# Scores moved into the graph stage, and expert weights split ahead of the second experts

### What is the reference?

```python
xn = layernorm(x)
# 32 graphs of 64 nodes, 8 heads; edge biases are scattered onto the scores
attn = einsum('bnhd,bmhd->bnmh', q, k) * scale
attn = attn.at[b_idx, loc_src, loc_dst].add(edge_attr @ We + be)
gnn = einsum('bnmh,bmhd->bnhd', softmax(attn), v) @ Wo + bo
mix = linear_attention(xn) @ w_out.T + b_out        # q / (q . sum k), context
x = x + gnn + mix
x = x + moe_A(layernorm(x))                         # hidden width 1024
xn = layernorm(x)
z = relu(concat([xn, mean over in-neighbours of xn]) @ w.T)
x = x + z + flow_attention(xn)
x = x + shared(x) + routed_B(x)                     # hidden width 256, b1, b2 per expert
```

### What was edited?

Attention projections: M (context times output weights) and the divided queries are stored as fp32, no longer split in halves.

```diff
-                for dst, part in ((G.mh_dram, Mh), (G.ml_dram, Ml)):
-                    sp.dma_start(dst, part...)
-                for s in range(max(0, 3 * b - 5), min(3 * b - 2, N_DEN)):
-                    sp.wait_ge(S.q_lo, s + 1 + BASE)
...
+                sp.dma_start(G.m_dram, M...)
+                for g in [g for g in range(N_TOK // D) if (g * DC + DC - 1) // 3 + 1 == b]:
+                    sp.wait_ge(S.d_used, g * DC + DC + BASE)
+                    for k in (2 * g, 2 * g + 1):
+                        sp.dma_start(G.q_dram[...], G.Q[:, :, k * BLK:(k + 1) * BLK]).then_inc(S.q_out, 16)
```

```diff
-                if g % 4:
-                    act.activation(row16[:, g % RING], far[:, g % 2], ACT.Relu, scale=-1.0, bias=1.0)
+                act.activation(row16[:, g % RING], far[:, g % 2], ACT.Relu, scale=-1.0, bias=1.0)
-                    if g % 4 == 0:
-                        dve.tensor_scalar(row16[:, n, i], number16[:, 0:P], rec[:, u, c + i, 8:9], None, ALU.is_equal)
...
+                if g % STEP == SCORED[-1] + 1:
+                    for r in range(2):
+                        act.activation(score[...][:, r], psM[r][:, 0:4 * GRAPH]..., ACT.Copy, scale=DH ** -0.5)
...
-                for i, (a, m) in enumerate(((mqh, Mh), (mqh, Ml), (mql, Mh))):
-                    mm = pe.matmul(psM[j][:, :], a[:, c, n], m[:, c], ...)
+                    pe.matmul(psM[0][:, :], G.ones[0:1, :], W.bsum[0:1, :], start=True, stop=False)
+                mm = pe.matmul(psM[0][:, :], mq[:, b % 2, c, j * P:(j + 1) * P], M[:, c], ...)
+            def scored(t, r):
+                for h in range(4):
+                    for i in range(2):
+                        mm = pe.matmul(psM[r][i * GRAPH:(i + 1) * GRAPH, ...], q[rows, b % 2, h, n], k[rows, b % 2, h, n])
...
-            sp.dma_start(G.adj_dram, adj[:, :]).then_inc(G.adj_out, 16)
-            store_mix(NT - 1)
```

```diff
+                sp.dma_start(score[:, t % 2], G.s_dram[:, n]).then_inc(score_in[t % 2], 16)
+                sp.dma_start(G.adj_dram[:, t * PIECE:(t + 1) * PIECE], G.adj[:, t * PIECE:(t + 1) * PIECE])
-                pool.tensor_tensor(G.X[:, t], G.X[:, t], W.bsum[:, :], ALU.add)
+                pool.tensor_tensor(a, a, score[:, t % 2], ALU.add).then_inc(S.score_added, 1)
-                for r in range(2):
-                    dve.scalar_tensor_tensor(out=heads[:, r], in0=psS..., scalar=DH ** -0.5, in1=bias[:, r], ...)
```

```diff
+            for t in range(NT):
+                sp.wait_ge(S.later_lo, t + 1 + BASE)
+                for i, half in enumerate((later_h, later_l)):
+                    sp.dma_start(split[t // EXPERTS][t % EXPERTS, :, i * 1024:(i + 1) * 1024], half[:, :])
+                if t + 1 < NT:
+                    load_later(t + 1)
+                if t + 2 < NT:
+                    load(t + 2)
...
+            def split_later(t):                  # ScalarE, after split(t)
+                act.wait_ge(S.later_in, t * 16 + 16 + BASE)
+                act.wait_ge(S.later_out, t * 32 + BASE)
+                act.activation(later_h[:, :], later[:, :], ACT.Copy).then_inc(S.later_hi, 1)
...
                 dve.scalar_tensor_tensor(out=token_tile(G.X, t), in0=z[:, u], ...)
+                dve.wait_ge(S.later_hi, t + 1 + BASE)
+                dve.tensor_tensor(later_l[:, :], later[:, :], later_h[:, :], ALU.subtract).then_inc(S.later_lo, 1)
```

```diff
+            def first_weights(g):
+                    if g >= 2:
+                        pool.wait_ge(S.hid_done, (g - 1) * FC + BASE)
+                        pool.wait_ge(S.gelu_done, (g - 1) * FC + BASE)
+                    gather(E.w1[g % 2][:, :].bitcast(F32), G.bw1_dram, G.wnew[:, g:g + 1], w1_in[g % 2], **bound)
+            def second_weights(g):
+                    if g >= 2:
+                        pool.wait_ge(S.y_ready, (g - 1) * 2 + BASE)
+                    gather(E.w2[g % 2][:, :].bitcast(F32), G.bw2_dram, G.wnew[:, g:g + 1], w2_in[g % 2], **bound)
...
+                    dve.tensor_tensor(y[:, u, j], psY[j][:, :], E.w2[u][:, TAIL:TAIL + D].bitcast(F32), ALU.add)
```

```diff
+            for t in range(NT):
+                if t >= RING:
+                    pool.wait_ge(x_ready, t - RING + 1 + BASE)
+                for k in range(TOPK):
+                    pool.indirect_dma_start(out=y[:, t % RING, k], ..., in_=G.ys_dram,
+                        in_offset=bass.IndirectOffsetOnAxis(ap=G.place[:, k * NT + t:k * NT + t + 1], axis=0))
```

More of the change, by code:

```diff
@@ L56 @@
 SLOTS = NST * SLOT_TILE
+W1ROW = 2 * 1024 + 2
+WROW = 2 * 1024 + D
 class Step:
@@ L685, in build_graph @@
         sums = ph.sb("sums", [P, 2, BCOLS])
-        Mh, Ml = (ph.sb(n, [P, PAIRS, D], F32R) for n in ("Mh", "Ml"))
-        mqh, mql = (ph.sb(n, [P, DC, BLK], F32R) for n in ("mqh", "mql"))
+        M = ph.sb("M", [P, PAIRS, D])
+        mq, q, k = (ph.sb(n, [P, 2, DC, BLK]) for n in ("mq", "q", "k"))
         mix = ph.sb("mix", [P, D])
+        score = W.bo
         psA = [ph.ps(f"psA{u}", [P, ACOLS]) for u in range(RING)]
@@ L746, in _ @@
                 load(m)
[L747 to L752, removed]
-            sp.dma_start(G.adj_dram, adj[:, :]).then_inc(G.adj_out, 16)
-            store_mix(NT - 1)
-            sp.wait_ge(S.weights_in, 16 * W.loads + BASE)
+                t, i = m // per_tile, m % per_tile
+                if i == 0 and t:
+                    store_scores(t - 1)
+                if i == 1 and t % 2 == 0 and 2 <= t < NT - 2:
+                    load_queries(t // 2 + 1)
+                if i == 2:
+                    store_mix(t)
+            store_scores(NT - 1)
+            sp.wait_ge(S.weights_in, 16 * 2 + BASE)
             sp.wait_ge(S.mix_out, 16 * NT + BASE)
+            sp.wait_ge(S.s_out, 16 * NT + BASE)
         @block.gpsimd
@@ L1124, in graph_attention @@
     with Phase(nc, "attn") as ph:
-        q, k, v = W.q, W.k, W.v
-        for buffers, name in ((q, "q1"), (k, "k1")):
-            buffers.append(ph.sb(name, [P, DC, BLK]))
+        v = W.v
         v.append(ph.sb("v1", [P, 2, HEADS, VW]))
         woh, wol = (ph.sb(n, [P, DC, D], F32R) for n in ("woh", "wol"))
-        mix = W.bo
+        mix, score = (ph.sb(n, [P, 2, D]) for n in ("mix", "score"))
         s = ph.sb("s", [P, 2, HEADS, GRAPH])
@@ L1298, in values @@
                     pe.wait_ge(S.o_ready, t * 2 + BASE)
+                if t % 2 == 0 and t:
+                    pe.wait_ge(v_in[t // 2 % 2], 16 * ((t // 2 + 1) // 2) + BASE)
                 for r in range(2):
@@ L1781, in __init__, with experts @@
         self.xs = sb("xs", [P, 2, 2, D])
-def experts(nc, G, w, pre, E, biased):
+def experts(nc, G, w, pre, E):
     F, w1, w2, w1h, w1l, xs = E.F, E.w1, E.w2, E.w1h, E.w1l, E.xs
@@ L1852, in store @@
                 sp.wait_ge(S.y_ready, done(g, 2) + BASE)
-                sp.dma_start(ys_dram[:, bass.ds(g, 1), :, :].rearrange("p a j d -> p (a j) d"),
-                             y[:, u]).then_inc(stored[u], 16)
-            loop(sp, NST, store)
+                sp.dma_start(ys_dram[:, g], y[:, :, :]).then_inc(stored[u], 16)
+            for g in range(NST):
+                store(g, g % 2)
             for u in range(2):
@@ L2029, in _ @@
         @block.sync
         def _(sp):
-            sp.dma_start(b2[:, :], w["B_b2"]).then_inc(S.w_in, 16)
             rows = out.rearrange("(t p) d -> p t d", p=P)
-            def body(t, u):
-                sp.wait_ge(S.x_ready, x_done(t) + BASE)
-                sp.dma_start(rows[:, bass.ds(t, 1), :].rearrange("p a d -> p (a d)"),
-                             token_tile(G.X, t)).then_inc(stored[u], 16)
-            loop(sp, NT, body)
-            for u in range(2):
-                sp.wait_ge(stored[u], 16 * NT // 2 + BASE)
@@ L2105, in neighbour_mean @@
-def neighbour_mean(nc, G):
+            for t in range(NT):
+                sp.wait_ge(x_ready, t + 1 + BASE)
+                sp.dma_start(rows[:, t], G.X[:, t]).then_inc(stored, 16)
+            sp.wait_ge(stored, 16 * NT + BASE)
+def neighbour_mean(nc, G, w):
     TCOLS = BUCKETS * 32
@@ L2114, in neighbour_mean @@
         z = ph.sb("z", [P, 2, D])
+        later, later_h, later_l = (ph.sb("later" + n, [P, 1024], F32R if n else F32) for n in ("", "_h", "_l"))
         psZ = [ph.ps(f"psZ{i}", [P, D]) for i in range(2)]
         psD = [ph.ps(f"psD{i}", [P, 2]) for i in range(2)]
-        names = "adj_in0 adj_in1 c_hi c_lo summed z_done deg_ready rdeg_ready z_ready x_ready".split()
+        names = "adj_in0 adj_in1 c_hi c_lo summed z_done deg_ready rdeg_ready z_ready x_ready later_in later_hi " \
+                "later_lo later_out tails_out".split()
         S = type("Sems", (), dict(zip(names, ph.sems(*names))))
@@ L2130, in _, with load, load_later @@
         def _(sp):
-            def load(t, u):
+            def load(t):
                 sp.wait_ge(S.summed, reuse(t) + BASE)
-                sp.dma_start(adj[:, u], G.adj_dram[:, bass.ds(t * TCOLS, TCOLS)]).then_inc(adj_in[u], 16)
-            loop(sp, NT, load)
```

(205 more changed lines are left out.)

420 lines of the change are left out of this document (161 added, 259 removed).

### What does the profiler show before the change?

One profiled execution on the slowest core, in us unless ns is written; L12 is line 12 of the kernel. 1 busy time (PEld: TensorE's weight loads), 2 busy tenths in 40 slices (PEclk: granted clock), 3 DMA queues, 4 the chain that ended last, 5 costly groups with the idle time before them and its releaser, 6 DMA issues. The chain is left out here.

```text
span 2722.3 us, 42477 instructions
## 1 busy us (share of the span) xinstructions
PE 2262.4 (83%) x14219; PEld 1874.2 (69%) x14219; DVE 1642.8 (60%) x2876; ACT 1132.9 (42%) x2452; POOL 1004.6 (37%) x1124
## 2 busy tenths in 40 slices
PE   5698886877749848999999949899898887797885
PEld 4697775555538627999999838688796576586771
DVE  6544556999967634666666557566212485545775
ACT  3211213999953315666666512111222221424650
POOL 0676775666643212332222232000000064304655
PEclk9899988999988978999999979899799888898995
DMA  7211555211134232414225133110210110213646
GB/s 241 81 52 36 202 168 194 79 52 55 48 153 150 87 120 63 154 58 150 82 84 204 51 133 100 48 52 23 82 32 1 39 47 16 101 32 108 193 139 193
DMA packets 114204, 265.76 MB, mean 98 GB/s; under 512 B 37176, under 2 KB 46136, under 8 KB 111104
## 3 DMA queue, kind: packets, MB, share of 16 engines
q1 hardware_dynamic: 76544, 171.09, 18.3%
q0 software_dynamic: 37232, 90.62, 10.9%
q10 hardware_dynamic: 272, 2.10, 0.2%
HBM read 253.30 MB, written 89.06 MB: 126 GB/s over the span
## 5 line engine op out<-in xcount | busy, mean ns | idle before, releaser
L2934 POOL DMA_INDIRECT rec_dram<-rec,rec_place x256 | 272.4, 1064 | 86.7 <-issue 80.4
L1978 PE MATMUL expertsA__psH<-expertsA__xh,expertsA__w1h 128*128 128x256 f32 x736 | 208.2, 283 | 9.5 <-DVE expertsA__w1l L1918 7.1
L1978 PE MATMUL expertsA__psH<-expertsA__xl,expertsA__w1h 128*128 128x256 f32 x736 | 207.2, 282 | 0.0
L1978 PE MATMUL expertsA__psH<-expertsA__xh,expertsA__w1l 128*128 128x256 f32 x736 | 207.2, 281 | 0.0
L881 PE MATMUL graph_psA<-graph_cols,graph_row 128*128 128x512 f16 x384 | 118.0, 389 | 87.2 <-DVE graph_cols L836 68.3
L836 DVE TENSOR_SCALAR graph_cols<-graph_number,graph_rec 128x512 f16<-128x512 f16 x384 | 161.6, 451 | 0.0
L1990 PE MATMUL expertsA__psY<-expertsA__w2h,expertsA__hh 128*128 128x512 f32 x368 | 147.9, 402 | 5.9 <-issue 5.9
L1978 PEld LDWEIGHTS expertsA__psH<-expertsA__xh,expertsA__w1h 128*128 128x128 f32 x736 | 139.7, 190 | 11.1 <-issue 7.3
L1990 PE MATMUL expertsA__psY<-expertsA__w2h,expertsA__hl 128*128 128x512 f32 x368 | 146.0, 397 | 0.0
L1990 PE MATMUL expertsA__psY<-expertsA__w2l,expertsA__hh 128*128 128x512 f32 x368 | 145.9, 396 | 0.0
L770 POOL TENSOR_TENSOR graph_bias<-graph_hot,graph_rec 128x256 f32<-128x256 f16 x192 | 123.3, 643 | 60.6 <-DVE graph_hot L832 60.6
(11 more groups left out here) (658 smaller groups left out, 7183.3 us busy)
## 6 DMA issues: line engine op xcount, KB each, us to landing
ys_dram<-expertsA__y SPq DMA_DIRECT2D x23, 512.0 KB, 2.8
ys_dram<-expertsB__y SPq DMA_DIRECT2D x23, 512.0 KB, 2.9
nmean_adj<-adj_dram SPq DMA_DIRECT2D x16, 512.0 KB, 3.6
av_dram<-aproj_av SPq DMA_DIRECT2D x8, 528.0 KB, 3.1
attn_v<-av_dram SPq DMA_DIRECT2D x8, 528.0 KB, 5.6
sort_owner<-key_dram SPq DMA_DIRECT2D x2, 2048.0 KB, 17.6
X<-in_x SPq DMA_DIRECT2D x1, 4096.0 KB, 33.3
rec_dram<-rec,rec_place POOLq DMA_INDIRECT x256
```

The costliest lines, as they stand in the source:

```text
L1978: mm = pe.matmul(psH[(u * FC + f) % RING][:, 0:BLK], a[:, c, n], b[:, c], start=(c + k == 0), stop=(c == DC - 1 and k == 2))
L2934: pool.indirect_dma_start(out=G.rec_dram, out_offset=bass.IndirectOffsetOnAxis(ap=G.rec_place[:, j:j + 1], axis=0), in_=G.rec[:, j], in_of ...
```

### How long did it take before?

| stretch of the trace (us) | what runs | length (us) | busy (us) |
|---|---|---|---|
| whole profiled run | time 2724.3, span 2722.3 | | PE 2262, DVE 1643, ACT 1133, POOL 1005 |
| 813.4 to 940 | graph attention | 126.6 | PE 117.6, DVE 91.5, DMA share 0.36 |
| 1590 to 1700 | products | 110.0 | PE 86.1, DVE 77.6 |
| 2313 to 2480 | route B, first slot of experts B | 167.0 | PE 136.3, DVE 74.6 |
| 2660 to 2722.3 | combine | 62.3 | POOL 35.5, DVE 35.1, DMA share 0.66 |

### Faster or slower?

Slower: a run takes 2.0% more time than it did.

The kernel takes 2781.5 us (median of four runs, 2778.3 to 2784.6) against 2725.1 us before: a ratio of 1.0202, 95% interval 1.0187 to 1.0218. It is 56 us slower, where 45 us less was forecast; whether by more than 2% is left open by the interval.

What follows compares the result with a forecast made beforehand. The prediction took the kernel as a row of hardly overlapping stages, each with its own bound; seven terms (-15, +15, -22, -14, +15, -10, -14) summed to -45 us: 2680 us, between 2645 and 2712.

Steps and rivals of the forecast that it cites:

- neighbour sums: Neighbour sums stage: weight splits wait for z of the tile before, next counts load after them; about 1 us per tile, +15 us.
- graph attention: Graph attention stage: bound by TensorE (118 of 127 us), which loses its scores; -14 us.
- projections: Attention projections: TensorE waits partly on VectorE, which loses the split of the quotients; half the query stores go; -15 us.
- graph stage: Graph stage: 50 us of row masks leave VectorE, ScalarE gains masks and score copies, reaching 322 us; +15 us.
- the idle time behind the 8 MB store: Store of the neighbour counts: 24.4 us with every engine idle go, as it is cut up beside the attention; -22 us.
- second experts: Second experts: splits leave the loop, weights come as twice the bytes into two buffers, DMA nearly fills; -10 us.
- combine: Combine: GpSimd's issue sets the pace; a copy and a loop turn per tile go; -14 us.
- the step that ScalarE becomes the bound: Graph stage: ScalarE goes from 286 to 322 us and replaces VectorE as the bound, with some waiting; +15 us.
- The way to the slower side: Whole kernel: about 2735 us if ScalarE's work and neighbour-sum stalls cost 35 us each and DMA-bound second experts take 20 us longer.

### Why was the prediction wrong?

Forecast was 2680 us, 45 us less than before; the kernel takes 2781.5 us, 56 us more. The sum failed in two of its seven terms, the neighbour sums and the graph attention; the other five (projections, graph stage, the idle time behind the 8 MB store, second experts, combine) came out at -15, +5, -24, -16 and -11 us where -15, +15, -22, -10 and -14 were forecast.

**The main cause: in the neighbour sums each tile waits for a round through the DMA queue, 99 us.** The stage went from 193.1 to 292.2 us, a tile from 11.1 to about 17.9 us. The prediction saw a round (the weight splits wait for the output of the tile before, the next counts are loaded only after them) but sized its cost as "about 1 us per tile: +15 us"; it is nearly 7 us per tile. It gave no working for the 1 us, and it did not follow VectorE's program order, which closes the round within one tile: the subtraction that makes the low half of tile t+1's weight piece, and so releases the load of tile t+3's counts, stands behind the low half and the column sum of tile t+2's counts, which need tile t+2's load. So one whole turn (6.3 us until the weight piece has landed, 2.4 us of ScalarE's splits until VectorE can begin, 9.1 us of VectorE's steps up to the subtraction) passes for every tile, and the two buffers of counts hide none of it. Moving only that subtraction ahead of the 6 us of VectorE's work on the next tile's counts, with SyncE's and ScalarE's orders as they were, brought the kernel to 2679.8 us (one run) and the stage to 193.2 us. Loading and splitting the counts ahead of the weight pieces, with VectorE's order as it was, brought the kernel to 2689.4 us; loading them ahead alone gave 2775.4 and splitting them ahead alone 2775.7 us (one run each), since each leaves the other leg of the same round. As these kernels move the same bytes and do the same work, neither the traffic nor the added splits are the cause.

VectorE and ScalarE execute in program order, which is what closes the round; the Trainium skill says the same ("TensorE: Matmul & The Clock Gate", section "Architectural detail: the array is 16× 32×32, not 1× 128×128": "ACT/DVE are strict FIFO"), and the trace agrees: ScalarE's half of a weight piece was done at 1773.8 us, yet VectorE began the subtraction that needs it only at 1782.94 us, after the steps that stand before it in its program.

**The second miss: graph attention, forecast -14 us, measured +22.7.** TensorE was rightly seen to have less work there (112.9 us busy against 117.6), but the scores, once taken out, come back through HBM: SyncE issued the load of a tile's scores only after a wait for GpSimd's sum of an earlier tile, behind 0.5 MB of counts and, in every other tile, 0.5 MB of values; GpSimd, in order, added the scores first and that tile's sum after. Again one turn per tile, 8.2 us (twelve tiles from one scores' load at 799.2 to that at 897.2 us), where 7.0 was the pace before (ten tiles from a load of queries at 833.8 to that at 903.7 us). With the load issued one tile earlier, in the same two buffers, the stage took 124.0 us and the kernel 2755.2 us. The prediction counted the work that left TensorE and not the wait that came in its place. Its size for that work was right: with the load ahead TensorE was busy for 103.4 us, 14 less than before. But the stage was then still only 5.7 us shorter than before (124.0 against 129.7); what holds the other 8 us stays open. In the trace of the change the scores' load went out at 861.18 us, right behind a sum of GpSimd's that ended at 860.3 and that SyncE waited for, and GpSimd began with these scores at 865.55. The Trainium skill says where such a wait is served ("DMA: Bandwidth & Descriptors", section "Anatomy of one DMA — SWDGE (gpsimd) path": "any semaphore wait happens on the issuing sequencer before dispatch"); the trace agrees: SyncE issued nothing between 851.8 us and 860.34 us, right at the end of that sum.

**What held.** The projections fell from 192.8 to 177.9 us without the split queries. The 24.4 us behind the 8 MB store went. In the graph stage ScalarE's work grew as forecast, to 302 of 318 us (322 were forecast), but VectorE stayed as full (299 us), so the step that ScalarE becomes the bound is not shown; the stage lost 5 us, not 15. The second experts gained 16 us in spite of the doubled bytes: DMA is now 86% busy there and TensorE 142 of 155 us.

The way to the slower side that the prediction named (ScalarE's extra work and the stalls of the neighbour sums at 35 us each, and the experts bound by DMA) was not the way it went: the neighbour sums alone were enough. Its time for that case is also added wrongly: 20, 20 and 30 us more than the sum of 2680 us make 2750 us, not 2735. With both rounds opened by order alone, the same work takes 2660.5 us, a ratio to the kernel before of 0.9764 (0.9748 to 0.9781). That is within the forecast range, but the sum as it stood had neither round opened.

### What carries over to other kernels?

When work is put beside a loop that was full, write down the circle of waits that it closes, link by link through every engine that runs in order, and count for each link of which tile it is: the tile before, or the one before that. If a load's release stands behind something that needs the load before it, one whole turn of latency passes per tile, and a second buffer hides nothing. Here the circle showed as a stretch with no full engine and equal tiles. The longest wait in the list need not be worth much (here, ScalarE's 191 us of waiting for the weight piece: with that leg alone taken out, 6 us were gained), and one instruction moved can open the circle (here 102 us).

### What did the runs show of the hardware that was not expected?

SyncE issued four transfers of 0.5 MB in one go in the neighbour sums (two stores, then two loads, 2.9 us of issuing). The two loads, of a weight piece and of counts, had landed 6.3 and 7.6 us after the first issue; from their own issue they took 5.5 and 5.9 us in the median, where in the kernel before a load of counts of that size, without the others beside it, took 3.6 us. The lines, first of the kernel before, then of the kernel after (KB each, median us to landing):

```profile
nmean_adj<-adj_dram SPq DMA_DIRECT2D x16, 512.0 KB, 3.6
```

```profile
nmean_adj<-adj_dram SPq DMA_DIRECT2D x16, 512.0 KB, 5.9
nmean_later<-in_B_W SPq DMA_DIRECT2D x16, 512.0 KB, 5.5
```

TensorE's granted clock in the middle of the neighbour sums was 0.85 of full speed with idle gaps of up to 5.6 us in every tile, and 1.00 once they were gone, with the counts loaded and split first; its busy time in the stage fell from 210.9 to 180.9 us for the same 800 matmuls, so a part of its busy time was the lower clock.

In the graph stage 96 small masks of VectorE (128 columns) took 521 ns each, more than those of 512 columns (451 ns). With them gone, the large ones took 499 ns, and of the 50 us taken from VectorE only 11 us came off its busy time in the stage (310 to 299 us). Why was not tried. ScalarE's copies of 256 scores out of PSUM into a strided order took 657 ns each, more than its 592 ns for 512 columns in order.
